# Graph attention on one core: threshold for masked rows put into the mask pass, reciprocals spread by ScalarE

### What is the reference?

```python
# two L layers (F = 128)
scores = where(adj == 0, -1e10, (q @ kk.T) / sqrt(128))
attn   = where(adj == 0, 0.0, softmax(scores))
x      = layer_norm(x + (attn @ x) @ Wc.T)
# the H layer, for each of 8 heads (width 32)
scores = where(adj == 0, -inf, (q @ k.T) / sqrt(32))
h      = softmax(scores) @ v
x      = layer_norm(concat(h) @ Wo + bo + x)
```

### What was edited?

In the mask pass the scalar that starts the row minimum becomes 1e28 instead of 3e38. For the L layers the row sum is raised to at least 0.5 and then inverted, where before the sum was inverted and multiplied by a comparison with the threshold: two small DVE instructions either way. In job R the comparison is gone, the reciprocal reads the sums directly, and the spread over 32 columns is an ACT copy that waits for the reciprocal.

```diff
-                                         scalar=BIG, op0=ALU.add, op1=ALU.min,
+                                         scalar=NONE_LEFT, op0=ALU.add, op1=ALU.min,
 ...
 (ScalarE, in its job stream)
+                if name == "R":
+                    act.wait_ge(r_h_ready, 2 * b + l + 1)
+                    act.wait_ge(done["RB"], FIRST + 2 * b + l)
+                    act.activation(r_wide.rearrange("p t h d -> p h t d"),
+                                   r_h[:].unsqueeze(3).to_broadcast([P, 4, NT, HD]), ACT.Copy)\
+                        .then_inc(r_wide_ready, 1)
 ...
 (VectorE, job R)
                     dve.wait_ge(exps, NT * (blk_.slot_of("H", 4 * g + 3, b) + 1))
-                    heads = slice(4 * g, 4 * g + 4)
-                    dve.scalar_tensor_tensor(sum_f[:], nm_h[:, heads], ALL_MASKED, sum_h[:, heads],
-                                             ALU.is_lt, ALU.mult).then_inc(sum_f_ready, 1)
-                    dve.wait_ge(sum_f_ready, G + 1)
-                    dve.reciprocal(r_h[:], sum_f[:]).then_inc(r_h_ready, 1)
-                    dve.wait_ge(r_h_ready, G + 1)
                     dve.wait_ge(done["RB"], FIRST + G)
-                    dve.tensor_copy(r_wide.rearrange("p t h d -> p h t d"),
-                                    r_h[:].unsqueeze(3).to_broadcast([P, 4, NT, HD]))\
-                        .then_inc(r_wide_ready, 1)
+                    dve.reciprocal(r_h[:], sum_h[:, 4 * g:4 * g + 4]).then_inc(r_h_ready, 1)
 ...
 (VectorE, L layers)
-                        dve.reciprocal(rinv_l[:], sum_l[:, l]).then_inc(rinv_ready, 1)
-                        dve.wait_ge(rinv_ready, L + 1)
-                        dve.scalar_tensor_tensor(r_l[:], nm_l[:, l], ALL_MASKED, rinv_l[:], ALU.is_lt,
-                                                 ALU.mult).then_inc(r_l_ready, 1)
+                        dve.tensor_scalar(some_l[:], sum_l[:, l], SUM_FLOOR, None, ALU.max).then_inc(some_ready, 1)
+                        dve.wait_ge(some_ready, L + 1)
+                        dve.reciprocal(r_l[:], some_l[:]).then_inc(r_l_ready, 1)
```

More of the change, by code:

```diff
@@ L16 @@
 UP = 16.0
-ALL_MASKED = 1e28
-BIG = 3e38
+NONE_LEFT = 1e28
+SUM_FLOOR = 0.5
 LOOP_SLOTS = [("H", 2, "i"), ("L", 1, "i+1"), ("H", 3, "i"), ("H", 4, "i"), ("H", 5, "i"), ("L", 0, "i+2"),
@@ L160, in graph_attention @@
         sum_h = sb("sum_h", [P, H, NT])
-        rinv_l = sb("rinv_l", [P, NT])
+        some_l = sb("some_l", [P, NT])
         r_l = sb("r_l", [P, NT])
-        sum_f = sb("sum_f", [P, 4, NT])
         r_h = sb("r_h", [P, 4, NT])
@@ L218, in graph_attention @@
         stacked = [sem(f"stacked{c}") for c in range(DC)]
-        rinv_ready, r_l_ready = sem("rinv_ready"), sem("r_l_ready")
-        sum_f_ready, r_h_ready, r_wide_ready = sem("sum_f_ready"), sem("r_h_ready"), sem("r_wide_ready")
+        some_ready, r_l_ready = sem("some_ready"), sem("r_l_ready")
+        r_h_ready, r_wide_ready = sem("r_h_ready"), sem("r_wide_ready")
         rb_ready, ot_ready = sem("rb_ready"), sem("ot_ready")
```

### What did one profiled run look like?

The page is one execution under the profiler, slowest core; times in us unless marked ns, Lnnn a source line. Parts: engine busy times, 40 slices in busy tenths (PEclk is TensorE's granted clock), DMA queues, the critical chain, the costliest instruction groups (busy, mean ns, idle before and its releaser), DMA issues.

```text
span 1395.7 us, 32222 instructions
## 1 busy us (share of the span) xinstructions
PE 1247.8 (89%) x9824; PEld 891.6 (64%) x9824; DVE 1138.8 (82%) x2929; ACT 920.9 (66%) x2082; POOL 339.7 (24%) x242
## 2 busy tenths in 40 slices
PE   5678998999999989999998999899999998999986
PEld 3456676676666667666666667667666666667663
DVE  3577888888798887879888788888879888798876
ACT  3246666766667677666766766676666766666764
POOL 0111114121421322132131312412132131312320
PEclk9888999999999999999999999999999999999999
DMA  5131050331405023040512405033140502404130
GB/s 166 39 98 51 12 152 31 97 84 39 112 30 151 31 74 107 23 129 30 132 49 57 123 2 151 31 92 90 37 114 30 151 31 60 121 15 106 36 87 31
DMA packets 77663, 104.74 MB, mean 75 GB/s; under 512 B 8065, under 2 KB 61313, under 8 KB 77569
## 3 DMA queue, kind: packets, MB, share of 16 engines
q1 hardware_dynamic: 75408, 95.98, 24.6%
q0 software_dynamic: 2160, 7.87, 1.6%
HBM read 61.87 MB, written 25.17 MB: 62 GB/s over the span
## 4 chain that ended last, share of the span: by engine, by line
PE 54%; DVE 24%; issue 14%; ACT 4%; DMA 1%; DVEq 1%; SPq 1%; ACTq 0%; POOL 0%; POOLq 0%
PE ps_j L575 21%; PE ps_t L588 12%; DVE masked_s L832 7%; PE ps_j L694 7%; PE ps_s L561 6%; PE ps_s L567 4%; DVE y_l L929 3%; DVE y_l L986 2%; ACT probs L744 2%; PE ps_j L625 2%; DVE y_f L1010 1%; DVE stats_F L852 1%; DVE stats_L L852 1%; DVE sum_f L939 1%; DVE parts L994 1%
## 5 line engine op out<-in xcount | busy, mean ns | idle before, releaser
L744 ACT ACTIVATE probs<-masked_s,nm_h 128x512 f32<-128x512 f32 x512 | 368.8, 720 | 213.8 <-DVE nm_h L832 209.2
L588 PE MATMUL ps_t<-ident,probs 128*128 128x128 f32 x2560 | 395.4, 278 | 16.2 <-ACT probs L744 16.1
L832 DVE CUSTOM_DVE_ANT_0 masked_s<-ps_s,mask_h 128x512 f32<-128x512 f32 x512 | 342.3, 682 | 43.0 <-issue 34.5
L588 PEld LDWEIGHTS ps_t<-ident,probs 128*128 128x128 f32 x2560 | 302.7, 142 | 106.8 <-issue 44.5
L750 ACT ACTIVATE pt_h<-ps_t 128x512 f32<-128x512 f32 x376 | 221.2, 588 | 125.1 <-PE ps_t L588 122.8
L567 PE MATMUL ps_s<-stack 128*128 128x512 f16 x512 | 196.3, 383 | 47.5 <-DVE nm_h L832 43.9
L575 PE MATMUL ps_j<-xw,pt_l 128*128 128x256 f16 x1536 | 187.0, 274 | 6.3 <-issue 5.2
L472 POOL TENSOR_TENSOR rstd_L<-var_eps_L,minus_half 128x4 f32<-128x4 f32 x32 | 32.8, 1024 | 602.8 <-DVE var_eps_L L862 602.8
L575 PEld LDWEIGHTS ps_j<-xw,pt_l 128*128 128x128 f16 x1536 | 148.4, 98 | 41.5 <-issue 10.6
L561 PE MATMUL ps_s<-kt,qt 128*128 128x512 f16 x384 | 104.7, 384 | 24.6 <-DVE nm_h L832 19.8
L694 PE MATMUL ps_j<-pt_h,v 128*32 128x256 f32 x2048 | 123.6, 382 | 0.0
(11 more groups left out here) (102 smaller groups left out, 1731.4 us busy)
## 6 DMA issues: line engine op xcount, KB each, us to landing
stack<-bounce SPq DMA_DIRECT2D x256, 128.0 KB, 3.4
bounce<-parts SPq DMA_DIRECT2D x32, 512.0 KB, 2.7
adj_t<-adj_dram SPq DMA_DIRECT2D x31, 512.0 KB, 3.9
x<-x_dram SPq DMA_DIRECT2D x16, 512.0 KB, 4.5
mask_a<-mask_a SPq DMA_DIRECT2D x16, 512.0 KB, 2.9
mask_h<-mask_a SPq DMA_DIRECT2D x64, 128.0 KB, 2.0
out_dram<-y_f POOLq DMA_DIRECT2D x15, 512.0 KB, 3.4
pt_h<-l_wq SPq DMA_DIRECT2D x2, 256.0 KB, 4.6
```

Source lines behind the costliest of these rows:

```text
L588: last = pe.transpose(ps_t[r % 2][:, t], probs[:, r, t * P:(t + 1) * P], ident[:])
L744: act.activation(probs[:, r], masked_s[:, r], ACT.Exp, bias=nm[:, n, r:r + 1], scale=-1.0, accum_out=total[:, n, r:r + 1]).then_inc(exps, 1)
L832: dve.tensor_tensor_reduce(out=masked_s[:, r], in0=ps_s[r % 2][:], in1=m[:, r], scale=-scale, scalar=BIG, op0=ALU.add, op1=ALU.min, accum_ ...
```

### How fast was the old version?

| what | value |
|---|---|
| median of 3 runs | 1397.18 us (1395.8 to 1399.53) |
| profiled execution, own time / span | 1397.61 us / 1395.7 us |
| busy share: PE, DVE, ACT, POOL | 89%, 82%, 66%, 24% |
| mean granted clock of TensorE | 0.977 |
| PE idle before scores (L567, L561), released by DVE nm_h | 43.9 and 19.8 us |
| PE idle before transposes (L588), released by ACT probs | 16.1 us |
| ACT exponential (L744), mean | 720 ns |
| ACT copy of 128x512 from PSUM (L750), mean | 588 ns |

### What was predicted before the run?

The prediction took PE, 89% busy, to bound the kernel except in short stretches where DVE falls behind. Its terms, 25 + 16 - 3 = 38 us gained, gave 1359 us, between 1335 and 1382 us.

### Did it help?

Faster: a run takes 2.7% less time than it did.

| | before | after |
|---|---|---|
| median, us | 1397.51 (1395.8 to 1399.53) | 1361.58 (1356.16 to 1378.45) |
| ratio after to before | | 0.9729, 95% interval 0.9689 to 0.9770 |

The changed kernel is faster by 2.7%. Its first profiled execution took 1378.45 us, the longest of its four, with a low-clock stretch in 11 of the 13 turns of the loop; the ratio is of the fast runs alone and leaves it out.

A forecast was written before the change was run, and what follows sets the result against it.

The forecast's parts named there:

- The stall's term: At each graph's first job R, PE's stall shrinks by about 1.6 of 2.18 us, 25 us in 16 graphs.
- The clock's term: Matmuls just after each graph's first-R stall: clock mostly holds, gaining 1.0 of 1.06 us per graph, 16 us in all.
- The second job R: At each graph's second R, ACT's copy may cost up to 0.2 us, 3 us in all.
- The way to a slower kernel: DVE's gain lost to next wait; exponentials 0.6 us later in 32 jobs, 19 us; about 1416 us; slower chance 0.07.
- The two small L instructions: In the L layers, two small instructions change places at equal cost.
- the main term: PE's stall at each graph's first job R shrinks, gaining 25 us in 16 graphs.

### Why was the prediction right in its total and wrong in two of its terms?

**The cause of the gain.** Job R turns row sums into reciprocals and spreads them over 32 columns, twice for each graph. Before, at the first job R of 14 of the 16 graphs, VectorE's (DVE's) comparison and then its spread came while GpSimd (POOL) was passing over 128x1024 tiles, and DVE was held until the pass ended: 1.12 us instead of 0.17, and 2.35 us instead of 0.43. TensorE (PE) stood still for 2.18 us behind that, in all 14. The prediction named this wait as what the change removes, and the runs bear it out. With the same DVE instructions merely placed ahead of the POOL passes, the kernel took 1361.15 us, against 1361.58 and 1362.66 us in the two sets of the changed kernel and about 1400 us before. With the spread put back on DVE in the changed kernel it took 1358.23 us; with the spread moved to ScalarE and the comparison kept, 1372.53 us. So the amount of work taken from DVE is not what counts: its comparisons and spreads took 60.6 us before, of which some 41 us was time held, and 19 us what they take when free. The Trainium skill, page "SBUF — State Buffer", section "Who interferes with whom", says that GpSimd and VectorE share one pair of ports under an exclusive lock, that a VectorE copy in a two-port mode contends for this pair, that a VectorE instruction with two SBUF inputs contends with a GpSimd instruction that reads SBUF, and that one with a single SBUF input outside those modes does not. The traces agree: the comparison (two inputs) and the copy were held, and the one-input reciprocal took 0.25 us beside a POOL pass. That the copy runs in a two-port mode is inferred from its being held.

**The stall's term was too small.** The prediction gave 1.6 of 2.18 us for each of 16 graphs, 25 us, net of ScalarE's copy. The stall was there in 14 graphs, not 16, and still the gain was larger. Measured over the span, PE's waits for the mask pass of H tiles fell from 43.9 to 9.3 us and those for `xt` from 8.5 to 3.4 us, while those for exponentials rose from 16.1 to 21.3 us: net 34.5 us, 2.5 us for each of the 14. ScalarE's copy costs PE 0.35 us at the first job R, not 0.6: its exponential starts 1.23 us after the job's first DVE instruction instead of 0.70 us, so 0.53 us later, and PE was at other matmuls until 0.35 us before the transposes.

**The clock's term was the step that failed.** The prediction put 1.0 us per graph, 16 us in all, on a low clock after each stall, and expected the clock mostly to hold once the stall was gone. Both parts missed. The low clock does not follow each such stall: of the 14 stalls of 2.18 us before, 7 were followed by it. Twelve like matmuls after the stall took 2.37 us in one turn (granted clock 0.56 from 739.60 to 743.00 us) and 1.47 us after an equal stall in another (granted clock 1.00). This is the second one, in PE's timeline and the table of windows:

```profile
573.77 0.39 PE L567 MATMUL ps_s<-stack 128*128 128x512 f16 x1 [2.18 <-DVE nm_h L832]
...
575.06 1.47 PE L575 MATMUL ps_j<-wc,xt 128*128 128x256 f16 x12 [0.46 <-DVE xt L867]
```

```profile
570.00:575.00 5.00, 2.42 (x19) 1.77 (x16) 4.93 (x8) 2.47 (x7) 2.74 (x2) 1.00 0.00 0
575.00:580.00 5.00, 4.94 (x40) 4.04 (x41) 3.69 (x10) 4.18 (x10) 0.00 (x0) 1.00 0.00 0
```

The granted clock is the 1.00 behind the five pairs of busy time and count. The same twelve matmuls thus differ by 0.90 us. The prediction's 1.06 us compared them with a row of the chain of waits 5 us later, and such a row takes 1.31 us at the full clock where the one behind the stall takes 1.47 us.

And the changed kernel still meets a low clock, at its other stall, where the loop's end makes PE wait. It followed that stall in 5 of 13 turns of one trace and 11 of 13 of the other. Two turns of the first of these:

```profile
534.71 0.82 PE L560 MATMUL ps_s<-kt,qt 128*128 128x512 f16 x3 [1.87 <-DVE nm_h L837]
...
614.79 1.43 PE L560 MATMUL ps_s<-kt,qt 128*128 128x512 f16 x3 [2.02 <-DVE nm_h L837]
```

The granted clock was 1.00 from 534.70 to 538.10 us and 0.51 from 614.79 to 618.20 us. Taken over the turns of the loop, the clock gave almost nothing: the 7 turns with a low clock before were together 9.1 us longer than full-clock turns, the 5 of the changed kernel 9.0 us. A full-clock turn went from 82.30 to 79.95 us in the mean, and 14 times that difference is 33 us, nearly the whole 33.6 us between the two spans.

**A cost not foreseen.** The prediction had nothing for the loop's end. The wait of PE for the mask pass at the loop's head grew from 19.8 to 25.3 us over 13 turns, as DVE's idle time at the jump back grew from 2.13 to 2.55 us in the mean. Four bare semaphore increments put behind each reciprocal of job R left PE's stall there at 1.83 us (1.95 without them, 1.52 before), so DVE's shorter program is not shown to be the cause. The kernels with longer jumps all had fewer DVE instructions than before, and the one with as many, with job R placed earlier, kept 1.55 us. The cause stays open. The Trainium skill, page "Runtime: NRT & Kernel Launch", section "Instruction fetch mechanics", says that a taken branch to a target outside the fetched window has to wait for its code; an idle time at each jump fits that, but no run here shows how its length comes about.

**The second job R** was priced at 3 us for ScalarE's copy. No wait before transposes appears at it in the turns of the loop, so it was about nothing. The way to a slower kernel that the prediction named, exponentials pushed back by 0.6 us at all 32 jobs, 19 us in all, did not come about either: PE's waits for exponentials grew by 5.2 us. The two small L instructions sit in no wait that changed.

Over the two traces PE's waits at the job and behind it fell by 34.5 us, its busy time by 3.9 us, and the loop's end took back 5.5 us: 32.9 us of the 33.6 us between the spans. The forecast was 25 + 16 - 3 = 38 us, and the medians differ by 36 to 38 us. The mechanism of the main term was right. That the total came out as well was luck: the stall was sized 9.5 us too low, the clock at least 12 us too high, the second job R 3 us too dear, and the loop's end was not in the sum.

### What carries over to other kernels?

Before an engine is relieved of work, look for instructions whose longest record is several times their median (here 2359 ns against 428 ns), and for what ran on GpSimd beside them: moving such an instruction ahead of the GpSimd pass can give nearly as much as moving it to another engine (here 2.0 against 2.3 us a turn). Two held instructions in a row do not cost the sum of their parts: the first is held to the end of one pass and so sends the second into the next. Removing the first gave all of the gain here; moving only the second away gave some 28 of 38 us. A clock loss read in one turn has to be looked up in the others before it is multiplied by their number.

### What did the runs show of the hardware that was not expected?

A VectorE copy of 128x512 fp32 within SBUF took 0.43 us free, 1.09 us when it started 0.8 us before the end of a GpSimd pass over 128x1024, and 2.35 us when it started 0.27 us after the start of one. After 14 equal stalls of 2.18 us, TensorE's granted clock fell 7 times and stayed full 7 times. The jump at the end of a loop left VectorE idle for 2.1 us in the median of one program (2.05 to 2.35 us) and for 2.3 to 2.8 us in programs of nearly the same length.
